# W_v less its last row, y's last channel as a one, and the sum of k taken from kx: one pre-norm transformer block on one core

## What was changed

The last channel of y is the constant one, and its true value (minus the sum of the other 255) is folded into W_v: each row of W_v loses W_v's last row, and the last row becomes b_v. For that, TensorE forms the new W_v in the prologue with four f32 products, and ScalarE copies it out. `mask_kv` then has one operation in place of three. For batches 2 and 3, the last row of kx is the sum of k, and one f32 product (`spread_ksum`) puts it on all partitions, in place of the eight products of `sum_k`. The order of TensorE's list at b = 1 and b = 2 changes: `sum_kx` and `spread_ksum` stand in front of `down(0)`, `project_q` behind it; VectorE's evictions of q follow behind `hidden(2)`. Declarations of tiles and semaphores and the layout of the constants are left out of the diff.

```diff
     c[:, C_EPS:C_IDENT] = np.repeat(eps, HEADS, axis=1)
     c[:, C_IDENT:C_MASK] = np.eye(P)
     head = np.arange(P) // D_HEAD
-    c[:, C_MASK:C_BV] = head[:, None] == head[None, :]
-    c[:, C_BV:] = bv.reshape(DH, P).T
+    c[:, C_MASK:C_MINUS_LAST] = head[:, None] == head[None, :]
+    c[P - 1, C_MINUS_LAST:C_LESS_LAST] = -1.0
+    c[:, C_LESS_LAST:C_END] = c[:, C_IDENT:C_MASK] + c[:, C_MINUS_LAST:C_LESS_LAST]
     return c
-def preln_block(nc, x, xt, wk, wq, wv, wo, w_up, w_gate, w_down, shared, out):
+def bv_row(bv):
+    r = np.zeros((1, R_END), np.float32)
+    r[0, P - 1] = 1.0
+    r[0, R_BV:] = bv
+    return r
+def preln_block(nc, x, xt, wk, wq, wv, wo, w_up, w_gate, w_down, shared, bvr, out):
     with ExitStack() as ctx:
         def sb(name, shape, dt=F32):
             return ctx.enter_context(nc.sbuf_tensor(name, [P, *shape], dt))
...
         cst = sb("cst", [C_END])
         wk_c, wq_c = sb("wk_c", [DH, D]), sb("wq_c", [DH, D])
         wk_hi, wk_lo, wq_hi, wq_lo = (sb(n, [DH, D], F32R) for n in ("wk_hi", "wk_lo", "wq_hi", "wq_lo"))
         wvT = sb("wvT", [DH, D])
+        wvT_less = sb("wvT_less", [DH, D])
+        one_bv = sb("one_bv", [R_END])
         woT = sb("woT", [DH, D])
         wu_raw = sb("wu_raw", [DH, F])
         wg_raw = sb("wg_raw", [DH, F])
...
             pair = down_ps if b == 1 and not first else (bank_a, bank_b)
             return pair[t // 2][:, part(t % 2)]
+        def from_kx(b):
+            return b > 1
         def ksum_ps(b):
-            return (down_ps[0] if b == 0 else bank_a)[:, D:2 * D]
+            return (down_ps[0] if b == 0 else bank_b if from_kx(b) else bank_a)[:, D:2 * D]
         def kx_ps(d, b):
             return (gate_ps if b == 0 else (bank_a, bank_b))[d][:, 0:D]
...
             sp.dma_start(wvT[:], wv.rearrange("(h p) d -> p h d", p=P)).then_inc(wv_in, 16)
             sp.dma_start(wg_raw[:], w_gate.rearrange("(h p) f -> p h f", p=P)).then_inc(ffn_in[1], 16)
             sp.dma_start(cst[:, C_IDENT:], shared[:, C_IDENT:]).then_inc(ident_in, 16)
+            sp.dma_start(one_bv[0:1, :], bvr).then_inc(bv_in, 16)
             sp.dma_start(woT[:], wo.rearrange("(h p) d -> p h d", p=P)).then_inc(wo_in, 16)
             load_xt(1)
             sp.dma_start(wd_raw[:], w_down.rearrange("(e p) d -> p e d", p=P)).then_inc(ffn_in[2], 16)
...
             nc.gpsimd.memset(mean_ones[:], 1.0 / D)
             nc.gpsimd.memset(ones[:], 1.0)
             nc.gpsimd.memset(minus_magic[:], -MAGIC)
+            nc.gpsimd.memset(y[:, :, D - 1:D], 1.0).then_inc(last_one, 1)
             nc.gpsimd.memset(ones_r[:].bitcast(F32), 1.0).then_inc(filled, 1)
             def rstd1_of(b):
...
             rstd1_of(1)
             pool.wait_ge(s_shift1, 2)
             for t in range(T):
-                last = nc.gpsimd.tensor_scalar(y[:, t], rows(x_all, 1)[:, t], rstd1[:, 1, t:t + 1], shift1[:, t:t + 1],
+                last = nc.gpsimd.tensor_scalar(y[:, t, 0:D - 1], rows(x_all, 1)[:, t, 0:D - 1], rstd1[:, 1, t:t + 1], shift1[:, t:t + 1],
                                                ALU.mult, ALU.add)
             last.then_inc(s_y, 1)
...
                 if b:
                     act.wait_ge(s_y_lo, b * T)
                 for t in tiles:
-                    last = nc.scalar.activation(y[:, t], rows(x_all, b)[:, t], ACT.Identity, scale=rstd1[:, b % 2, t:t + 1],
+                    last = nc.scalar.activation(y[:, t, 0:D - 1], rows(x_all, b)[:, t, 0:D - 1], ACT.Identity, scale=rstd1[:, b % 2, t:t + 1],
                                                 bias=shift1[:, t:t + 1])
                 if t == T - 1:
                     last.then_inc(s_y, 1)
...
             def copy_ksum(b):
                 act.wait_ge(s_ksumps, b + 1)
-                if b:
-                    act.wait_ge(s_kv_full, b)
-                else:
-                    act.wait_ge(s_q_ksum, 1)
-                nc.scalar.copy(ksum[:], ksum_ps(b)).then_inc(s_ksum, 1)
+                act.wait_ge(s_q_ksum, b)
+                nc.scalar.mul(ksum[:], ksum_ps(b), -1.0 if from_kx(b) else 1.0).then_inc(s_ksum, 1)
             def copy_kxT(b):
                 for i, d in enumerate(KX_ORDER):
                     act.wait_ge(s_kxps, b * DH + i + 1)
+                    if b:
+                        act.wait_ge(s_kvps, b)
                     nc.scalar.copy(kxT[:, d], kx_ps(d, b)).then_inc(s_kxT, 1)
+            def copy_wv():
+                act.wait_ge(s_wvps, 1)
+                nc.scalar.copy(flat(wvT_less[:]), down_ps[0][:]).then_inc(s_wv, 1)
             def high_of_qz(b):
                 for h in range(DH):
...
             scaled_x(0, (2, 3))
             high_of_y(0)
             sum_abs(0, wu_raw)
-            copy_ksum(0)
             high_of_xT(1)
+            copy_wv()
             copy_kxT(0)
             sum_abs(1, wg_raw)
             high_of_qz(0)
...
                     high_of_hidden(1, b)
                 silu_of_up(2, b)
                 high_of_hidden(2, b)
-                copy_ksum(a)
                 if b:
                     copy_kxT(a)
+                    copy_ksum(a)
                     silu_of_up(3, b)
                 else:
+                    copy_ksum(a)
                     silu_of_up(3, b)
                     copy_kxT(a)
                 high_of_hidden(3, b)
...
             def normalise_q_sums(b):
                 dve.wait_ge(s_q, b * T + T)
                 if b:
-                    dve.wait_ge(s_ksum, b + 1)
+                    dve.wait_ge(s_ksum, b)
                     sums = ksum[:]
                 else:
                     dve.wait_ge(s_ksumps, 1)
...
             def mask_kv(b):
                 dve.wait_ge(s_kvps, b + 1)
-                for h in range(DH):
-                    last = nc.vector.scalar_tensor_tensor(kv_full[:, h], ksum[:, part(h, P)], bv_col[:, h:h + 1],
-                                                          kv_ps(b)[:, part(h, P)], ALU.mult, ALU.add)
-                last.then_inc(s_kv_full, 1)
-                dve.wait_ge(s_kv_full, b + 1)
-                nc.vector.tensor_tensor(kvT[:], kv_full[:], mask.unsqueeze(1).broadcast_to([P, DH, P]), ALU.mult).then_inc(s_kv, 1)
+                nc.vector.tensor_tensor(kvT[:], kv_ps(b).rearrange("p (h c) -> p h c", c=P),
+                                        mask.unsqueeze(1).broadcast_to([P, DH, P]), ALU.mult).then_inc(s_kv, 1)
             def low_of_qz(b):
                 for h in range(DH):
...
                     low_of_k(0, a)
                     hidden(1, b)
                     low_of_k(1, a)
+                hidden(2, b)
+                if b:
                     for t in range(T):
                         evict_q(t, a)
-                hidden(2, b)
                 if a < LAST:
                     dve.wait_ge(x_in[a], 16)
                     norm1_stats(a + 1)
...
                     project_pair(j, ps, wk_hi, wk_lo, s_kps, b)
             def project_q(b):
                 for j, ps in enumerate((bank_a, bank_b)):
-                    pe.wait_ge(s_k, b * T + 2 * j + 2)
+                    pe.wait_ge(s_ksum if j else s_kxT, b if j else b * DH + DH)
                     project_pair(j, ps, wq_hi, wq_lo, s_qps, b)
+            def spread_ksum(b):
+                pe.wait_ge(s_kxT, b * DH + 1)
+                mm(ksum_ps(b), minus_last, kxT[:, 1], start=True, stop=True).then_inc(s_ksumps, 1)
+            def less_last_row_of_wv():
+                pe.wait_ge(wv_in, 16)
+                pe.wait_ge(ident_in, 16)
+                pe.wait_ge(bv_in, 16)
+                pe.wait_ge(s_q_ksum, 1)
+                ps = down_ps[0]
+                mm(ps[:, part(0)], ident, wvT[:, 0], start=True, stop=False)
+                mm(ps[:, part(0)], minus_last, wvT[:, 1], start=False, stop=True)
+                mm(ps[:, part(1)], less_last, wvT[:, 1], start=True, stop=False)
+                mm(ps[:, part(1)], one_bv[0:1, R_ONE:R_BV], one_bv[0:1, R_BV:R_END], start=False, stop=True).then_inc(s_wvps, 1)
             def sum_k(b):
                 pe.wait_ge(s_k_hi, b * 2 + 2)
-                if b > 1:
-                    pe.wait_ge(s_q, b * T + 2)
                 for t in range(T):
                     mm(ksum_ps(b), ones_r[:], k_hi[:, t], start=t == 0, stop=False)
                 if b == 0:
...
                 pe.wait_ge(s_y_hi, b + 1)
                 for d in KX_ORDER:
                     ps, f = kx_ps(d, b), part(d, P)
-                    if d:
-                        if b > 1:
-                            pe.wait_ge(s_q, b * T + T)
-                    else:
-                        pe.wait_ge(s_ksum, b + 1)
+                    if from_kx(b):
+                        pe.wait_ge(s_k_lo, b * 2 + 2)
+                    elif d == 0:
+                        pe.wait_ge(s_ksum, b)
                     for t in range(T):
                         mm(ps, y_hi[:, t, f], k_hi[:, t], start=t == 0, stop=False)
```

(49 more changed lines are left out.)

## The computation

```python
def _layernorm(x, axis=-1, eps=1e-05):
    m = jnp.mean(x, axis=axis, keepdims=True)
    v = jnp.var(x, axis=axis, keepdims=True)
    return (x - m) / jnp.sqrt(v + eps)
...
        def proj(W, bias):
            y = jnp.einsum('bnm,dm->bnd', x, W) + bias
            return y.reshape(b, n, h, d).transpose(0, 2, 1, 3)
        Q = jax.nn.relu(proj(Wq, bq))
        K = jax.nn.relu(proj(Wk, bk))
        V = proj(Wv, bv)
        ...
        Q = Q * decay
        K = K * decay
        KV = jnp.einsum('bhnd,bhne->bhde', K, V)
        Ksum = K.sum(axis=2)
        Z = 1.0 / (jnp.einsum('bhnd,bhd->bhn', Q, Ksum)[..., None] + EPS)
        out = jnp.einsum('bhnd,bhde->bhne', Q, KV) * Z
        out = out.transpose(0, 2, 1, 3).reshape(b, n, h * d)
        return jnp.einsum('bnm,dm->bnd', out, Wo) + bo
...
        up = jnp.einsum('bsd,ed->bse', x, wu)      # wu, wg, wd: ternary weights, one scale each
        gate = jnp.einsum('bsd,ed->bse', x, wg)
        hidden = jax.nn.silu(up) * gate
        return jnp.einsum('bse,de->bsd', hidden, wd)
    x = L0_attn_x                                  # (4, 512, 256), 16 heads of 16, hidden width 1024
    x = x + _L0_attn_ref(_layernorm(x, axis=-1), ...)
    x = x + _L0_ffn_ref(_layernorm(x, axis=-1), ...)
    return x
```

## The kernel as it stood

| what | value |
|---|---|
| time, median of 3 (lowest, highest) | 172.77 us (172.17, 173.16) |
| the profiled execution's own time | 172.87 us |
| its span in the trace | 171.1 us |
| granted TensorE clock, mean | 0.998 |
| TensorE (PE) busy | 160.4 us, 94% of the span |
| VectorE (DVE) busy | 119.7 us, 70% |
| ScalarE (ACT) busy | 94.8 us, 55% |
| GpSimd (POOL) busy | 88.9 us, 52% |
| chain that ended last, by engine | PE 75%, DVE 13%, POOL 5%, issue 3% |
| stage b = 1 (71.1 to 108.3 us) | PE busy 36.93 of 37.20 us |
| stage b = 2 (108.3 to 145.5 us) | PE busy 37.02 of 37.20 us |
| prologue, 17.0 to 37.1 us | PE busy 19.21 of 20.10 us |

### One profiled run, no edit

How to read it: one execution, slowest core, us unless ns; L and a number is a source line. 1 busy time by engine, 2 the same in 40 slices (tenths; PEclk the granted TensorE clock), 3 DMA queues, 4 the chain that set the end, 5 groups by cost and what they waited for, 6 DMA issues and landing times.

```text
span 171.1 us, 2869 instructions
## 1 busy us (share of the span) xinstructions
PE 160.4 (94%) x1079; PEld 118.3 (69%) x1079; DVE 119.7 (70%) x252; ACT 94.8 (55%) x154; POOL 88.9 (52%) x102
## 2 busy tenths in 40 slices
PE   6998979999499899999999999999999999999991
PEld 2487968973377695788777686678976777556570
DVE  0477987978899777577699678487697585643263
ACT  3259878678633576664334586563325518454540
POOL 2267699787881496221943594224702851154500
PEclk9999999999999999999999999999999999999999
DMA  4999991000000000012000000030000000030003
GB/s 150 393 401 371 348 368 66 2 4 2 0 2 0 0 4 0 0 47 79 0 2 0 4 0 0 0 126 0 0 0 0 4 0 0 0 126 4 0 0 123
DMA packets 8478, 11.23 MB, mean 66 GB/s; under 512 B 400, under 2 KB 6800, under 8 KB 8464
## 3 DMA queue, kind: packets, MB, share of 16 engines
q1 hardware_dynamic: 7632, 9.97, 16.8%
q10 hardware_dynamic: 832, 1.08, 1.8%
HBM read 8.95 MB, written 2.10 MB: 65 GB/s over the span
## 4 chain that ended last, share of the span: by engine, by line
PE 75%; DVE 13%; POOL 5%; issue 3%; ACT 1%; DVEq 1%; POOLq 0%
PE up L1011 7%; PE down L1034 7%; PE gate L1018 7%; PE gate L1011 7%; PE up L1018 7%; PE down L1035 7%; PE bank_b L1060 3%; PE bank_a L974 2%; DVE q L606 2%; DVE hid L702 2%; POOL wd_raw L339 2%; PE bank_b L965 2%; DVE k_lo L612 1%; DVE qz_lo L656 1%; PE bank_a L887 1%
## 5 line engine op out<-in xcount | busy, mean ns | idle before, releaser
L346 POOL TENSOR_TENSOR hid_lo<-hid,hid_hi 128x512 f16<-128x512 f32 x27 | 32.1, 1191 | 57.6 <-ACT hid_hi L471 57.6
L702 DVE SCALAR_TENSOR_TENSOR hid<-silu,hid_scale,gate 128x512 f32<-128x512 f32 x31 | 23.1, 746 | 18.5 <-PE gate L1018 10.6
L471 ACT CAST hid_hi<-hid 128x512 f16<-128x512 f32 x31 | 19.2, 619 | 25.6 <-DVE hid L702 24.3
L1034 PE MATMUL down<-qdT,hid_hi 128*128 128x256 f16 x128 | 29.6, 273 | 2.5 <-DVE q L606 2.5
L465 ACT ACTIVATE silu<-up,up_scale 128x512 f32<-128x512 f32 x32 | 21.9, 685 | 16.8 <-PE up L1018 16.8
L1035 PE MATMUL down<-qdT,hid_lo 128*128 128x256 f16 x128 | 29.6, 272 | 0.0
L1011 PE MATMUL up<-y2T_hi,quT 128*128 128x512 f16 x64 | 19.3, 381 | 0.1
L1011 PE MATMUL gate<-y2T_hi,qgT 128*128 128x512 f16 x64 | 19.0, 379 | 0.0
L1018 PE MATMUL gate<-y2T_lo,qgT 128*128 128x512 f16 x64 | 19.0, 379 | 0.0
L1018 PE MATMUL up<-y2T_lo,quT 128*128 128x512 f16 x64 | 19.0, 379 | 0.0
L1034 PEld LDWEIGHTS down<-qdT,hid_hi 128*128 128x128 f16 x128 | 12.5, 98 | 6.4 <-issue 3.0
(11 more groups left out here) (245 smaller groups left out, 378.7 us busy)
## 6 DMA issues: line engine op xcount, KB each, us to landing
xt_raw<-in_xt_dram SPq DMA_DIRECT2D x3, 512.0 KB, 10.3
x_all<-in_x_dram SPq DMA_DIRECT2D x3, 512.0 KB, 9.7
out_dram<-x_all SPq DMA_DIRECT2D x3, 512.0 KB, 3.0
wu_raw<-in_w_up_dram SPq DMA_DIRECT2D x1, 1024.0 KB, 8.7
wg_raw<-in_w_gate_dram SPq DMA_DIRECT2D x1, 1024.0 KB, 10.7
wd_raw<-in_w_down_dram SPq DMA_DIRECT2D x1, 1024.0 KB, 13.0
x_all<-in_x_dram SPq DMA_DIRECT2D x2, 256.0 KB, 4.5
out_dram<-x_all SPq DMA_DIRECT2D x2, 256.0 KB, 2.2
```

The lines of the kernel that those rows point to most:

```text
L346: nc.gpsimd.tensor_tensor(hid_lo[:, i], hid[:, i], hid_hi[:, i], ALU.subtract).then_inc(s_hid_lo, 1)
L471: nc.scalar.copy(hid_hi[:, e % HID_BUFS], hid[:, e % HID_BUFS]).then_inc(s_hid_hi, 1)
L702: nc.vector.scalar_tensor_tensor(hid[:, e % HID_BUFS], silu[:, e % 2], hid_scale[:], gate_ps[e % 2][:], ALU.mult, ALU.mult).then_inc(s_hid, 1)
L1034: mm(ps, hid_hi[:, e % HID_BUFS, tok], qdT[:, e], start=e == 0 and t % 2 == 0, stop=False, skip_group_check=True)
```

## On the chip

Change in run time: +9.9%.

The changed kernel takes 189.84 us (189.30 to 190.84), against 172.77 us: slower by the ratio 1.0993, with a 95% interval of 1.0957 to 1.1029, or by 17.1 us.

A forecast was written before the change was run, and what follows sets the result against it. TensorE was taken to bound stages b = 1 and b = 2, so new waits count in full: 172.8 + 6.7 (b = 1) + 4.6 (b = 2) + 1.7 (prologue) - 0.2 (mask) = 185.6 us, range 181.0 to 188.5.

The forecast's parts named there:

- The direction: Whole kernel: slower than before, chance 0.95, against 0.03 for faster and 0.02 for same.
- TensorE bounds these stages: Stages b = 1 and b = 2: TensorE busy 36.93 and 37.02 of 37.20 us, so every wait costs time.
- kx, moved up, would stand for GpSimd's y_lo: At b = 1, TensorE wants y_lo at 81.4 us; GpSimd makes it from 81.54 to 84.34: about 2.7 us lost.
- q would come late: At b = 1, qz comes at 98.0, wanted at 95.2; W_o's products 6.7 us late; b = 2 about 4.6.
- the prologue costs about 1.7 us: Prologue: four f32 products, some 1.9 us, and a copy ahead of kx's copies delay batch 0's attention about 1.7 us.
- the short mask returns 0.2 us: The shorter mask was claimed to give back 0.2 us of the total.
- the sum of k from kx saves some 0.4 us: Stages b = 1 and b = 2: eight products, about 0.93 us, replaced by one of 0.55; 0.4 us saved twice.
- the pricing of a wait: TensorE's list at b = 1 and b = 2: waits counted in full, 6.7 and 4.6 us, without a clock term.

## Afterwards

### Why the prediction was wrong: the waits were priced at full clock

The changed kernel takes 189.84 us, 17.1 us more than the 172.77 us of before. The main cause is the place of kx and of Q in TensorE's list at the stages b = 1 and b = 2: with that order alone, and all the arithmetic of before, the kernel took 185.11 us, and with Q put back in front the changed kernel took 177.04 us. On top of the waits comes TensorE's granted clock, which fell to 0.50 three times while the kernel's products ran: with the waits filled by products of zeros, so that it did not fall, the changed kernel took 184.5 us. The direction and the waits were forecast; the sum, 185.6 us with a range of 181.0 to 188.5, was too low, as it had no term for the clock.

- That TensorE bounds these stages, so that each wait in its list is lost time, held: the stages b = 1 and b = 2 grew by 8.18 and 5.68 us, and with one wait taken out they shrank again (the next point).
- That kx, moved up, would stand for GpSimd's y_lo by about 2.7 us a stage, held: by the starts of its products TensorE lost 2.7 us there at b = 1. The working had TensorE want y_lo at 81.4 us, where its own terms (78.4 + 1.74 + 0.94) give 81.1; a wait of 0.28 us for k_lo, which it did not name, makes up the difference. With GpSimd making y_lo ahead of the low part of hidden slice 1, and nothing else changed, the changed kernel took 181.3 us, 8.5 us less, and the wait for y_lo was gone; part of the 8.5 us is the clock's.
- That q would come late, and with it qz and qz_lo, so that W_o's product is 6.7 us late at b = 1 and 4.6 us at b = 2, held in size. With products of zeros in the waits, which keep the clock up and shorten no wait, the two stages are 6.54 and 4.32 us longer than before.
- That the prologue costs about 1.7 us and the short mask returns 0.2 us was near. Up and gate of batch 0 start 1.35 us later in the trace, though one pair of traces does not settle it: with the old prologue they started at 36.26 and 37.13 us, with the new one at 38.27 to 39.38 us. Stage b = 0, at full clock, is 0.24 us shorter than before. Timed with only the one in y, the new W_v and the short mask, and the waits filled, the kernel took 173.9 us, 0.9 us more than the 173.0 us of the kernel before beside it.
- That the sum of k from kx saves some 0.4 us in each of two stages failed as a gain, though the one f32 product that spreads it takes only 0.43 us at full clock, not 0.55. With Q in front it made the stages 0.63 and 0.44 us longer than eight products do, since the sum of k then comes behind kx and q's normalisation waits 1.39 us for it.
- The step that failed is the pricing of a wait: the prediction took each for its own length, with TensorE at full clock behind it. The trace of after shows three stretches of some 3.4 us at a granted clock of 0.50, 1.2 GHz: one in stage b = 0, behind a wait of 2.54 us for q, and one each at b = 1 and b = 2, behind the waits for y_lo or from within them. With products of zeros in the waits the clock stayed at 1.00 and the time was 184.5 us, within 1.1 us of the forecast; the stages b = 0, 1 and 2 were shorter by 1.50, 1.64 and 1.36 us. The missing term is thus 4.5 us in the traces and 5.3 us in the times. Of the 4.5 us, 3.0 belong to the waits that the new order made; the 1.5 us of stage b = 0 stand behind a wait that the kernel before has as well, so that pricing the new waits alone would not have found them.

The Trainium skill, "TensorE: Matmul & The Clock Gate", in "What's actually happening", has a gate that lets all or half of the clock's pulses through, by how busy the array has been. The traces agree: 1.00 or 0.50, and 0.12 or 0.21 us from one product of 256 columns to the next. The Trainium skill says on the same page, in "HAM oscillation — how this bites in real kernels", that a burst behind a wait, of some 3 to 5 us in its example, can start at the low rate. The waits here were shorter, 2.54 us for q and at most 0.70 us for one part of y_lo; the products at the low rate were the down product behind the wait for q, at b = 1 the second half of kx, and at b = 2 the last product with y_lo and that half.

Left open: why the clock fell behind some waits and not behind others. The kernel before has a wait of 2.55 us for q, and its profiled execution shows no fall behind it; all four kernels profiled with that wait unfilled beside after, the one with the old prologue among them, show one. Of 20 timed executions of the kernel before on record, 8 had a mean granted clock of 0.989 or 0.990 and 12 one of 0.997 to 0.999; by an estimate from the stretches above (half of 3.4 us in a span of 171.1), a mean lower by 0.01 is one fall more, so the same kernel seems to have one in some executions and not in others. Where it lies in those is not known, as no trace of them was kept. In the changed kernel the wait of 2.37 us for qz at b = 1 has none behind it, while with y_lo early the same wait has.

### What to carry to other kernels

When a product is moved forward in an engine's list, look up for each of its operands when it is made now, not only whether it is ready where the product stood: in the kernel before, y_lo was ready at 84.3 us, early enough for the place that kx had, but at its new place TensorE lost 2.7 us over it. A wait that opens on a saturated TensorE is to be priced with what the granted clock may take behind it, here about 1.5 us for each of the three falls; products of zeros in the waits returned that. A fall that runs into a further wait can cost next to nothing: with y_lo made earlier, one ran ahead of the wait for qz_lo and only shortened it, from 1.59 to 0.43 us. Work saved in front of a dependent chain was worth nothing here, where the saving made the chain start later.

### What the runs showed of the hardware that was not expected

That waits as short as these should be followed by a fall of TensorE's granted clock to 0.50: 2.54 us for q, 1.23 us for the copy of kx, and, for the operands of kx, 0.28, 0.70 and three times 0.30 us with products between them; yet one of 2.37 us and the 1.59 us soon after it were not, and the same 1.23 us were followed by a fall in one only of the four profiled kernels that have this wait unfilled. And that products of zeros whose results nobody reads, 54 in one execution, kept the clock at 1.00 from the first product to the last in the profiled execution, and at a mean of 0.998 to 1.000 in the three others.
